# The place of the score transposes among TensorE's products

**Trace summary.** How to read it: one execution, slowest core, us unless ns; L and a number is a source line. 1 busy time by engine, 2 the same in 40 slices (tenths; PEclk the granted TensorE clock), 3 DMA queues, 4 the chain that set the end, 5 groups by cost and what they waited for, 6 DMA issues and landing times.

```text
span 860.3 us, 15324 instructions
## 1 busy us (share of the span) xinstructions
PE 813.7 (95%) x5632; PEld 751.6 (87%) x5632; DVE 719.1 (84%) x1796; ACT 532.4 (62%) x1003; POOL 183.3 (21%) x156
## 2 busy tenths in 40 slices
PE   5687999999999999999999999999999999999975
PEld 5487898989999898989989898998989899898964
DVE  4677898989989898998989898898989889897764
ACT  3343758576675947567585757758675774858352
POOL 1222212112131211222131112213111221312101
PEclk9799999999999999999999999999999999999987
DMA  7152150806135080713407070431608043100001
GB/s 226 62 86 62 50 99 1 160 13 113 61 71 102 7 155 13 122 51 86 87 27 134 14 148 24 87 87 37 124 13 160 14 94 79 52 24 1 26 1 49
DMA packets 150572, 60.66 MB, mean 71 GB/s; under 512 B 119265, under 2 KB 137825, under 8 KB 150497
## 3 DMA queue, kind: packets, MB, share of 16 engines
q1 hardware_dynamic: 148640, 57.59, 31.9%
q10 hardware_dynamic: 1856, 2.10, 0.7%
HBM read 51.26 MB, written 8.42 MB: 69 GB/s over the span
## 4 chain that ended last, share of the span: by engine, by line
PE 53%; DVE 31%; issue 6%; ACT 6%; POOL 2%; DMA 1%; DVEq 0%; ACTq 0%; SPq 0%; POOLq 0%
PE ps L1159 49%; DVE square L849 4%; DVE edge_lo L830 3%; DVE resid L931 3%; DVE stats L935 2%; DVE z L997 2%; DVE turn_lo L726 2%; DVE inc L803 2%; DVE z L1011 2%; PE ps L1222 2%; POOL square_sum L464 1%; DVE XT_lo L726 1%; DMA x_sb<-in_x_dram 1%; PE ps L1266 1%; DVE X_pair L944 1%
## 5 line engine op out<-in xcount | busy, mean ns | idle before, releaser
L1159 PE MATMUL ps<-node_hi,inc 128*128 128x256 f32 (+1 forms) x512 | 83.5, 285 | 1.7 <-ACT node_hi L642 1.7
L1159 PE MATMUL ps<-node_lo,inc 128*128 128x256 f32 x512 | 82.3, 283 | 0.2 <-DVE node_lo L726 0.2
L473 POOL TENSOR_TENSOR rstd<-var_eps,minus_half 128x4 f32<-128x4 f32 x16 | 24.4, 1527 | 262.7 <-DVE var_eps L921 262.7
L726 DVE TENSOR_TENSOR att_lo<-expo,att_hi 128x512 fp32r<-128x512 f32 x64 | 73.6, 1188 | 4.1 <-ACT att_hi L603 3.7
L1159 PEld LDWEIGHTS ps<-node_hi,inc 128*128 128x128 f32 x512 | 70.8, 191 | 2.5 <-ACT node_hi L642 2.5
L726 DVE TENSOR_TENSOR hid_lo<-hid,hid_hi 128x512 fp32r<-128x512 f32 x64 | 45.4, 710 | 32.8 <-ACT hid L626 32.8
L1159 PEld LDWEIGHTS ps<-node_lo,inc 128*128 128x128 f32 x512 | 70.5, 191 | 0.7 <-DVE node_lo L726 0.4
L576 ACT ACTIVATE incT<-adjT 128x2048 fp32r<-128x2048 f32 x14 | 26.8, 1918 | 68.3 <-issue 68.3
L1159 PE MATMUL ps<-wk_hi,XT_hi 128*128 128x260 f32 (+1 forms) x256 | 68.1, 348 | 1.0 <-DVE XT_lo L726 1.0
L1159 PE MATMUL ps<-wk_hi,XT_lo 128*128 128x260 f32 (+1 forms) x256 | 66.9, 343 | 0.0
L1159 PE MATMUL ps<-wk_lo,XT_hi 128*128 128x260 f32 (+1 forms) x256 | 66.6, 342 | 0.0
(11 more groups left out here) (153 smaller groups left out, 2349.1 us busy)
## 6 DMA issues: line engine op xcount, KB each, us to landing
adj_sb<-in_adj_dram SPq DMA_DIRECT2D x16, 1024.0 KB, 5.3
adj_blocks<-in_adj_dram SPq DMA_DIRECT2D x56, 256.0 KB, 6.2
x_sb<-in_x_dram SPq DMA_DIRECT2D x16, 512.0 KB, 6.6
out_dram<-out_sb SPq DMA_DIRECT2D x16, 512.0 KB, 3.3
square<-in_adj_dram SPq DMA_DIRECT2D x16, 256.0 KB, 5.4
square_sum<-Dn_rows SPq DMA_DIRECT2D x16, 256.0 KB, 3.2
adjT<-in_L_gnn_W_dram ACTq DMA_DIRECT2D x2, 512.0 KB, 8.3
Dn_rows<-Dn_turned SPq DMA_DIRECT2D x64, 0.5 KB
```

What stands on the lines that cost most here:

```text
L726: eng.tensor_tensor(dst, src, high.bitcast(f32), ALU.subtract).then_inc(done, 1)
L1159: last = eng.matmul(dst[:, 0:width], stationary, moving, start=(n == 0), stop=(n == len(terms) - 1))
```

**Old kernel.**

| | before |
|---|---|
| time, median of 3 runs | 861.71 us (861.29 to 862.10) |
| the profiled execution: time, span | 862.13 us, 860.3 us |
| mean granted TensorE clock | 0.981 |
| TensorE matmul busy | 813.7 us (95%) |
| VectorE busy | 719.1 us (84%) |
| ScalarE busy | 532.4 us (62%) |
| GpSimd busy | 183.3 us (21%) |
| chain that ended last | TensorE 53%, VectorE 31%, ScalarE 6%, issue 6% |

**Computes.**

```python
Xw = X @ Wv + bv
sj = Xw @ aw[:d, 0]
si = Xw @ aw[d:, 0]
e = leaky_relu(sj[:, None, :] + si[:, :, None] + ab[0], negative_slope=0.2)
alpha = A * exp(e)
transition = alpha / (sum(alpha, axis=-1, keepdims=True) + 1e-12)
for k in range(3):
    H = H + Xk @ Wk[k] + bk[k]
    Xk = transition @ Xk
return relu(H)
```

**Modification.** TensorE's stream of `body` gets one product of the second layer, that of the first X tile, ahead of the score transposes in place of behind them. Work, data and the other engines' streams stay as they are.

```diff
                 z2_product(r)
+                z10_product(r, 0)
                 spread_scores(r, first_layer)
-                z10_product(r, 0)
                 if first_layer:
                     hidden(s)
                 z10_product(r, 1)
```

**Forecast.** The prediction took TensorE to bound the kernel, busy 813.7 of 860.3 us. It summed 861.7 - 2.0 (15 samples x 0.13) + 0.5 (last sample) to about 860.3 us and predicted 860.4 us, range 858.4 to 862.6.

**Outcome.** The kernel now needs 0.81% less time.

The kernel takes 854.36 us after the change (median of 4 runs, 852.91 to 855.71) against 861.5 us before: the ratio is 0.9919, 95% interval 0.9898 to 0.9939. It is faster by 7.1 us, 0.8%.

The account below looks back on a forecast made before the run.

Parts of the forecast that it names:

- the last sample: Last sample, no hidden product: TensorE already waits 2.12 us for the attention chain; later transposes lengthen it by about 0.5 us.
- the size of the slot: TensorE before the score transposes: filling the wait for VectorE's score copy brings the hidden product 0.48 us earlier.
- the later start of ScalarE: First leaky activation: the moved product makes the transposes end near 432.56, 0.42 us after that activation's present start.
- ScalarE's own pace: Leaky to fourth hidden split: 2.36 us plus 3 x 1.19 gives 438.49 against 438.62 now, leaving about 0.13 us.
- ScalarE is next in line: Fourth hidden split: ScalarE takes over as the limit at 438.49, where TensorE would allow 438.14.
- near 856: Whole kernel: the time if the whole wait before the score transposes were gained.
- my case for the other side: ScalarE's chain 0.1 us a sample later or without slack elsewhere, each first hop 0.1 us later: 863.7 us; slower: 0.13.

**Why the prediction was wrong.**

I predicted 860.4 us (858.4 to 862.6), nearly no change. The kernel took 854.36 us, outside the range. My reasoning was that TensorE would gain 0.48 us a sample, that ScalarE, started later, would then set the pace and leave 0.13 us of it, and that the last sample would lose 0.5 us: 861.7 - 2.0 + 0.5, which is 860.2.

The main cause of the result: in each sample TensorE stood still in front of the score transposes until VectorE had copied the scores (5.7 us over the 16 samples in its waits, and none after), and the product moved ahead of them fills this gap. The period of a sample fell from 49.73 to 49.21 us, 0.52 us in each of 14 periods, 7.3 us; the fifteenth sample adds 0.3 us, and the later attention costs the last one 0.4 us: 7.2 us, measured 7.1. That the slot was idle is shown by the kernel before with two useless matmuls put in it: 646.85 us for thirteen samples against 646.71, and 860.81 us in all. That filling it is the whole gain is shown by the change with only three of the six matmuls ahead: 639.46 us against 639.65.

- **Right: the size of the slot.** I put TensorE's gain at 0.48 us a sample. In the sample I had read, counted from the start of its X Wk[2] product, the first layer's hidden product ended and the next product began 10.80 us in before and 10.28 us in after: 0.52 us, and as much in the mean period.
- **Right: the later start of ScalarE.** Its first leaky activation waits for the transposes, which now come later. I put the delay at 0.42 us; it was 0.35.
- **Wrong, and decisive: ScalarE's own pace.** The step was that a pair of hidden activations takes 1.19 us, and 2.36 us pass from the leaky activation to the first hidden split, so that ScalarE takes over as the limit and of 0.48 us only 0.13 is left. (A hidden split is the activation that writes the high part of a hidden product, `hid_hi`; there are four in a sample.) The 2.36 us hold a wait for TensorE, in these rows of the kernel before:

```profile
433.28 1.19 ACT L597 ACTIVATE expo<-expo 128x512 f32<-128x512 f32 x2
433.76 0.63 PE L1159 MATMUL ps<-turn_lo,w_hi 128*128 128x512 f32 x2
```

The first hidden split followed at 434.50, 1.22 us behind the start of these two exponentials and 0.11 us behind the modelled end of the matmuls it reads (434.39). After the change, with the hidden product long done, the same distance is 1.04 us (426.96 to 428.00), and 1.05 us with half of the product ahead, where ScalarE starts as early as before. So it had waited about 0.18 us, and no bracket told so. For the 1.19 us a pair I have no row: the pairs stood 1.32 and 1.40 us apart, at TensorE's pace. Without waits ScalarE takes 2.20 us to the first hidden split and 1.14 us for a pair (428.00, 429.14, 430.28, 431.42 after the change): 2.20 + 3 x 1.14 = 5.62 us in place of my 5.93. These 0.31 us, with the 0.07 us that its start was put too late, are the 0.38 us a sample that I took away: the fourth split came 0.51 us earlier and not 0.13.

- **Right, but only just: ScalarE is next in line.** Its fourth hidden split comes exactly at its own pace after the change, and 0.21 us behind TensorE's next product (431.42, 431.21), a lag of 0.20 before (438.62, 438.42). With the first tile's hidden product also put ahead of the transposes, these came another 1.66 us later, the first hop came 1.6 us later and the kernel took 885.73 us. So ScalarE had no slack to speak of, but not the deficit of 0.38 us that I had worked out. The chain that ended last agrees, with ScalarE's share up from 6% to 22%.
- **Right: the last sample.** It loses because nothing hides the attention chain there. I said 0.5 us; from the score copy to the first hop it went from 8.72 to 9.11 us, and with the old order in this sample alone it is 8.72 again. The profiled last sample is 1.6 us longer in all, and the rest goes with the clock (0.77 against 0.82 behind the first hop), which I had not put into the sum.
- **The range.** I had the full gain as a case "near 856" and left it outside, as I did with my case for the other side, 863.7 us. The sum turned on a difference of two engines' paces, each read to a tenth of a microsecond and taken 15 times: 0.3 us too much in one of them was worth 4.6 us, more than my range had room for.

In a run of hidden activations without a wait the trace has 0.57 us start to start, at durations of 0.68 to 0.74 us each. The Trainium skill's page "ScalarE: Activation LUTs" (section "What ACT_TABLE_LOAD costs") gives an activation with a pointer bias as 280 ns + 0.833 ns per column, and back-to-back ones as overlapping by about 93 ns; by that one of 512 columns has an estimated pace of 0.61 us. The trace agrees that they overlap, and its measured pace decides: the page's figures come out 0.04 us high for these.

**What to carry to other kernels.**

A short wait that an engine meets once in every sample of a long loop is worth its full length if independent work of the same engine can be put in it, and a part of that work is enough: three matmuls gave in the steady samples what six did. Whether the consumers can bear the delay is a race of two paces, so take the second engine's pace only from a stretch where it ran without any wait, from start to start, and check a suspicious row against the end of what feeds it; brackets leave small waits out. Where the race comes out within a few tenths of a microsecond, both outcomes belong in the range.

**What the runs showed of the hardware.**

- With the transposes moved behind the first hidden product, TensorE waited 1.2 us a sample in front of its sum of squares, with the first hop directly behind. In 5 of 14 samples the granted clock then fell to 0.50, its lower level, for 3.4 us. Four matmuls of 258 columns took 1.20 us there (at 155.54), against 0.72 us in the same place of a sample at full clock (at 463.30), and such a sample took 1.3 us more. The Trainium skill's page "TensorE: Matmul & The Clock Gate" (Part 1) has two states of this clock, 1.2 and 2.4 GHz; the trace agrees: such a stretch holds 3.4 us at 0.50 and the rest at 1.00, and its 0.97 is a mean over both. I had not expected the clock to fall after so short a wait; the 0.35 us wait in the kernel before left it at 1.00 over thirteen samples.
- The end of the kernel, where TensorE waits more, varies by the clock too: from the first hop of the last sample on, the same instructions took 24.6 to 24.7 us at a clock of 0.81 to 0.83 in three profiles, and 25.9 to 26.1 us at 0.76 to 0.77 in the three others. What decides between the two was not tried.
- The same instructions at the start of the program took 3.2 us less in one execution than in the others: the first steady product began at 76.46 us with a clock of 1.00 over the first 50 us, and at 79.66 to 79.95 us with 0.90 in five others. What set the clock apart there is not known. For a change of less than a per cent the period of the steady samples is the better measure than two spans.
